# Self-attention with precomputed values in fp32r, and the first norm taken by ScalarE

**Trace summary.** One profiled execution on the slowest core, in us unless ns is written; L12 is line 12 of the kernel. 1 busy time (PEld: TensorE's weight loads), 2 busy tenths in 40 slices (PEclk: granted clock), 3 DMA queues, 4 the chain that ended last, 5 costly groups with the idle time before them and its releaser, 6 DMA issues.

```text
span 1894.2 us, 44279 instructions
## 1 busy us (share of the span) xinstructions
PE 1811.0 (96%) x14040; PEld 1358.6 (72%) x14040; DVE 1457.2 (77%) x4492; ACT 1075.5 (57%) x2440; POOL 335.6 (18%) x301
## 2 busy tenths in 40 slices
PE   5579999999999999999999999999999999999988
PEld 4457777777777777777777777777777777777766
DVE  6688777787877787877778787777887777878752
ACT  1355666555566655566655556665555665555552
POOL 2120221121122122012212102211211221220210
PEclk9789999999999999999999999999999999999999
DMA  4110111111111111011111111111101111110000
GB/s 121 24 37 26 24 47 47 47 47 33 29 32 47 47 47 46 25 24 46 47 47 47 36 34 25 47 47 47 47 27 24 44 47 47 47 39 32 14 26 25
DMA packets 205743, 75.57 MB, mean 40 GB/s; under 512 B 150273, under 2 KB 205186, under 8 KB 205714
## 3 DMA queue, kind: packets, MB, share of 16 engines
q1 hardware_dynamic: 205714, 75.21, 15.6%
HBM read 53.93 MB, written 16.78 MB: 37 GB/s over the span
## 4 chain that ended last, share of the span: by engine, by line
PE 87%; ACT 6%; DVE 4%; issue 2%; DMA 0%; SPq 0%; DVEq 0%; ACTq 0%
PE UA L1378 17%; PE UB L1378 5%; PE UB L1320 5%; PE UA L1320 5%; PE PV L1320 5%; PE TA L1345 3%; PE TB L1456 3%; PE GT L1388 3%; PE TA L1456 3%; ACT QKs L697 3%; PE TA L1285 3%; PE TA L1186 3%; PE TB L1186 3%; PE TB L1320 2%; ACT hs_all L707 2%; PE UA L1396 2%
## 5 line engine op out<-in xcount | busy, mean ns | idle before, releaser
L1378 PE MATMUL UA<-W2f,hs_all 128*128 128x256 f32 x1536 | 350.8, 381 | 11.1 <-ACT hs_all L707 8.0
L1378 PEld LDWEIGHTS UA<-W2f,hs_all 128*128 128x128 f32 x1536 | 286.5, 190 | 76.6 <-ACT hs_all L707 23.7
L1039 DVE TENSOR_TENSOR C<-qT,QKs 128x512 f32<-128x512 f32 x256 | 171.2, 689 | 95.1 <-ACT qT L716 85.3
L601 POOL TENSOR_TENSOR Ng<-HT,gnw_b 128x256 f32<-128x256 f32 x128 | 99.8, 779 | 789.6 <-ACT HT L729 789.6
L580 POOL TENSOR_TENSOR xg<-x,gnb_b 128x1024 f32<-128x1024 f32 x32 | 84.1, 2627 | 683.0 <-ACT ot L671 646.0
L1378 PE MATMUL UB<-W2f,hs_all 128*128 128x256 f32 x512 | 115.8, 379 | 0.0
L615 ACT ACTIVATE lv<-ve 128x4 f32<-128x4 f32 x95 | 19.0, 200 | 163.6 <-DVE ve L834 163.6
L1378 PEld LDWEIGHTS UB<-W2f,hs_all 128*128 128x128 f32 x512 | 95.0, 190 | 11.7
L697 ACT ACTIVATE QKs<-DD 128x512 f32<-128x512 f32 x64 | 38.3, 598 | 105.4 <-PE DD L1345 105.4
L968 DVE COPY acs<-DD 32x256 f32<-32x256 f32 x32 | 13.2, 412 | 97.1 <-PE DD L1281 97.1
L1345 PEld LDWEIGHTS TA<-xn2T,ctxT 32*128 32x128 f32 x512 | 63.3, 190 | 26.8 <-issue 24.3
(11 more groups left out here) (328 smaller groups left out, 5086.1 us busy)
## 6 DMA issues: line engine op xcount, KB each, us to landing
xin<-x SPq DMA_DIRECT2D x32, 512.0 KB, 3.5
blocks<-ctx SPq DMA_DIRECT2D x256, 64.0 KB, 1.9
vc<-ctx SPq DMA_DIRECT2D x32, 512.0 KB, 3.5
out<-ot SPq DMA_DIRECT2D x32, 512.0 KB, 2.9
Ev<-xn SPq DMA_DIRECT2D x512, 1.0 KB
hs_all<-L_ffn_W SPq DMA_DIRECT2D x4, 512.0 KB, 8.7
E<-xn SPq DMA_DIRECT2D x128, 16.0 KB
T<-tok SPq DMA_DIRECT2D x128, 8.0 KB, 1.7
```

What stands on the lines that cost most here:

```text
L601: pool.tensor_tensor(Ng[:, b, :].rearrange("p (k n) -> p k n", k=2), HT[:, b % 2, :, 0:P], gnw_b[:, :].rearrange("p (k n) -> p k n", k=2), ...
L1039: dve.tensor_tensor(C[:, b % 2, :, half], dx[hf].rearrange("p (h i) -> p h i", h=HEADS), QKs[:, b, :, half], ALU.mult)\
L1378: ins = pe.matmul(OB[b][:, 0:D], hs_all[:, k, b * S:(b + 1) * S], W2f[:, k, :], start=(i == 0), stop=(i == KH - 1))
```

**Starting point.**

| what | before |
|---|---|
| median of 3 runs | 1894.96 us |
| lowest, highest | 1893.61, 1895.69 us |
| the profiled execution, its own time | 1895.91 us |
| span of its profile | 1894.2 us |
| PE (TensorE matmul) busy | 1811.0 us, 96% |
| PEld (TensorE weight load) busy | 1358.6 us, 72% |
| DVE (VectorE) busy | 1457.2 us, 77% |
| ACT (ScalarE) busy | 1075.5 us, 57% |
| POOL (GpSimd) busy | 335.6 us, 18% |
| chain that ended last | PE 87%, ACT 6%, DVE 4%, issue 2% |
| mean granted TensorE clock | 0.987 of full |

**Task.**

```python
def layer(x, ctx):                       # per sequence: x [128, 256], ctx [128, 256]
    # 1. single-head self-attention, with a piecewise factor on the scores
    h = layernorm(x)
    q, k, v = split(h @ W_qkv + b_qkv)
    a = softmax(sps_pro(q @ k.T * SCALE))            # sps_pro: s * mult(sigmoid(s))
    x = x + (a @ v) @ W_proj + b_proj
    # 2. gated cross-attention, 8 heads of 32, decay matrix D from the gates
    h = layernorm(x)
    C = (qh @ kh.T) * D / TAU                        # keys and values are ctx
    x = x + groupnorm(C @ vh / (max(|sum C|, exp(-max_d)) + 1e-6))
    # 3. FFN, 256 -> 1024 -> 256, with low-rank additions made of 16 tokens of h
    h = layernorm(x)
    return x + gelu(h @ W1' + b1) @ W2' + b2
```

**Change tried.** Values V = xn1 times `Wvp` are computed for the coming group, together with q, in fp32r with high and low parts (three products each). The row term of the scores comes out of four more columns of the same product, in place of four VectorE reductions. Attention is then one fp32 matmul for each sequence, `attend`, the weights times V, whose result goes straight into the addition to x. The first norm's statistics and root move to the gates' place in the step, and ScalarE applies it; the moments and scales of the other two norms are taken in shared instructions. Banks of the up projection, of `qk`, of `down` and of the new pieces are assigned anew; `down(1)` is split and laced into the attention part, `turn_xn1` goes before `turn_h(3)`; x is loaded a second time into `xb`; several buffers are shared (`y`, `PT`, `xn1h`, `xn1l`).

```diff
+DV = D + 4
-        UP = UAB + [PV, TAB[1]]
-        QKB = [TAB[0], QQ, GT, DD]
+        UP = UAB + [PV, TAB[1], TAB[0], UAB[1], PV, TAB[1]]
+        QKB = [UAB[0], QQ, GT, DD]
-        OB = [UAB[0], UAB[0], UAB[1], UAB[0]]
+        OB = [UAB[0], TAB[0], GT, UAB[0]]
+        VB = [QQ, DD, UAB[1], PV]
+        XB = [TAB[1], TAB[1], UAB[0], UAB[0]]
...
# ScalarE
+            def apply_first(it):
+                act.wait_ge(nmr_ok.h, nmr_ok.at(it, 1))
...
+                for b in range(G):
+                    ins = act.activation(xn1[:, b, :], xin[:, b, :], ACT.Identity, bias=nmr[:, b:b + 1],
+                                         scale=rs[:, 0, b:b + 1])
+            def evac_xn1h(it, banks):
+                act.wait_ge(up_mm.h, up_mm.at(it, KH))
+                for c in range(KD):
+                    act.activation(xn1h[:, c, :], banks[c][:, :], ACT.Copy).then_inc(xn1h_ok.h, 1)
+            def keep_v(it):
+                act.wait_ge(rowterm_ok.h, rowterm_ok.at(it, 1))
+                for b in range(G):
+                    act.wait_ge(v_mm.h, v_mm.at(it, b + 1))
+                    act.activation(V[:, b, :], VB[b][:, 0:DV], ACT.Copy).then_inc(v_ok.h, 1)
-                def px_copy(m):
-                    act.wait_ge(px_mm.h, px_mm.at(it, m + 1))
-                    act.activation(pxT[:, m, :], TAB[m][:, :], ACT.Copy).then_inc(px_ok.h, 1)
                 if coming:
-                    evac_xn1T(it)
-                if cross:
-                    ln_root(2, it)
+                    evac_xn1h(it, (QQ, DD))
+                    keep_v(it)
+                    evac_qT(it, 0)
+                if own or cross:
+                    ln_root(slice(1 if own else 2, 3 if cross else 2), norms_ve_ok, norms_rs0_ok, it)
                 if coming:
-                    evac_qT(it, 0)
                     evac_qT(it, 1)
-                if own:
-                    ln_root(1, it)
...
# VectorE
+            def xn1_low(it):
+                dve.wait_ge(up_mm.h, up_mm.at(it, KH))
+                for c in range(KD):
+                    dve.wait_ge(xn1h_ok.h, xn1h_ok.at(it, c + 1))
+                    dve.tensor_tensor(xn1l[:, c, :], xn1T[:, c, :], xn1h[:, c, :].bitcast(F32), ALU.subtract)\
+                       .then_inc(xn1l_ok.h, 1)
-            def row_terms(it, link):
-                for b in range(G):
-                    product = (sc, band_a)[b // 2][:, (b % 2) * D:(b % 2) * D + D]
-                    ins = dve.tensor_tensor_reduce(product, xn1[:, b, :], wrow[:, :], 1.0, 0.0, ALU.mult, ALU.add,
-                                                   rowterm[:, b:b + 1])
-                link(ins)
-                dve.tensor_scalar(rowterm[:, :], rowterm[:, :], c0[:, 0:1], None, ALU.add).then_inc(rowterm_ok.h, 1)
+            def row_terms(it):
+                dve.wait_ge(v_ok.h, v_ok.at(it, 0))
+                dve.tensor_scalar(rowterm[:, :], V[:, :, D], c0[:, 0:1], None, ALU.add).then_inc(rowterm_ok.h, 1)
...
# TensorE
-            def project_q(it, m, k):
-                pe.wait_ge(xn1T_ok.h, xn1T_ok.at(it, 2))
-                ins = pe.matmul(TAB[m][:, :], A_w[:, k, m * P:(m + 1) * P], xn1T[:, k, :],
-                                start=(k == 0), stop=(k == 1))
+            def project(it):
+                pe.wait_ge(xn1h_ok.h, xn1h_ok.at(it, KD))
+                pe.wait_ge(dexp_ok.h, dexp_ok.at(it, 2 * G))
+                pe.wait_ge(HT_ok.h, HT_ok.at(it, G))
+                for b in range(G):
+                    for w in (Wvh, Wvl):
+                        for k in range(KD):
+                            pe.matmul(VB[b][:, 0:DV], xn1h[:, k, b * S:(b + 1) * S], w[:, k, :],
+                                      start=(w is Wvh and k == 0), stop=False)
+                pe.wait_ge(x2_ok.h, x2_ok.at(it, 2))
+                pe.wait_ge(ot_ok.h, ot_ok.at(it, 2))
+                for m in range(KD):
+                    for w in (Awh, Awl):
+                        for k in range(KD):
+                            pe.matmul(TAB[m][:, :], w[:, k, m * P:(m + 1) * P], xn1h[:, k, :],
+                                      start=(w is Awh and k == 0), stop=False)
+                pe.wait_ge(xn1l_ok.h, xn1l_ok.at(it, KD))
+                for b in range(G):
+                    for k in range(KD):
+                        ins = pe.matmul(VB[b][:, 0:DV], xn1l[:, k, b * S:(b + 1) * S], Wvh[:, k, :],
+                                        start=False, stop=(k == 1))
+                    ins.then_inc(v_mm.h, 1)
+                for m in range(KD):
+                    for k in range(KD):
+                        ins = pe.matmul(TAB[m][:, :], Awh[:, k, m * P:(m + 1) * P], xn1l[:, k, :],
+                                        start=False, stop=(k == 1))
+                    ins.then_inc(qT_mm.h, 1)
# in up(i)
-                    elif i >= 4:
+                    elif i == 4:
+                        pe.wait_ge(sc_ok.h, sc_ok.at(it, 1))
+                    elif i >= 5:
                         pe.wait_ge(h_ok.h, h_ok.at(it, i - 3))
# in down(b, part)
+                    if part[0] == 0 and b == 0:
+                        pe.wait_ge(QKs_ok.h, QKs_ok.at(it, 7))
...
-                def mix(m):
-                    pe.wait_ge(PT_ok.h, PT_ok.at(it, 1))
-                    for b in range(G):
-                        ins = pe.matmul(TAB[m][:, b * S:(b + 1) * S], xn1[:, b, m * P:(m + 1) * P],
-                                        PT[:, b * S:(b + 1) * S], start=True, stop=True)
-                def values(b):
-                    pe.wait_ge(px_ok.h, px_ok.at(it, 2))
-                    for k in range(KD):
-                        ins = pe.matmul(TAB[b // 2][:, (b % 2) * D:(b % 2) * D + D], pxT[:, k, b * S:(b + 1) * S],
-                                        Wvp[:, k, :], start=(k == 0), stop=(k == 1))
+                def attend(b):
...
+                    ins = pe.matmul(XB[b][:, (b % 2) * D:(b % 2) * D + D], PT[:, b * S:(b + 1) * S], V[:, b, 0:D],
+                                    start=True, stop=True)
```

More of the change, by code:

```diff
@@ L128, in build @@
     FFN = Stage(2, NG + 1)
+    NORMS = Stage(0, NG)
     ctx = ExitStack()
@@ L144, in per_step, with run @@
             return c
-        def run(engine, step, chain=None):
+        def run(engine, step, chain=None, end=NG - 1):
             for it in range(FIRST_LOOPED):
                 step(it)
-            with engine.Fori(FIRST_LOOPED, NG - 1) as it:
+            with engine.Fori(FIRST_LOOPED, end) as it:
                 step(it)
@@ L153, in run @@
                     chain.end(LOOPED)
-            for it in range(NG - 1, LAST + 1):
+            for it in range(end, LAST + 1):
                 step(it)
         ident = sb("ident", [P, P])
-        A_w = sb("A_w", [P, KD, D])
-        Wvp = sb("Wvp", [P, KD, D])
+        Awh, Awl = (sb(n, [P, KD, D], F32R) for n in ("Awh", "Awl"))
+        Wvh, Wvl = (sb(n, [P, KD, DV], F32R) for n in ("Wvh", "Wvl"))
+        wcol = sb("wcol", [P, KD])
+        nmr = sb("nmr", [P, G])
         cq = sb("cq", [P, KD])
-        wrow = sb("wrow", [P, D])
         c0 = sb("c0", [P, 1])
@@ L191, in build @@
         xin = sb("xin", [P, G, D])
+        blocks = sb("blocks", [P, 2, N])
         xn1 = sb("xn1", [P, G, D])
@@ L202, in build @@
         rinv = sb("rinv", [P, G])
-        PT = sb("PT", [P, N])
-        pxT = sb("pxT", [P, KD, N])
+        PT = sc
+        V = sb("V", [P, G, DV])
+        xb = sb("xb", [P, G, D])
         x2 = sb("x2", [P, G, D])
@@ L257, in build @@
         ot = sb("ot", [P, G, D])
[L259 to L266, removed]
+        stat = sb("stat", [P, 3, G, 6])
+        mean, half_gap, ve, lv, rs0, nt, rs = (
+            sb(n, [P, 3, G]) for n in ("mean", "half_gap", "ve", "lv", "rs0", "nt", "rs"))
         def bank(name):
@@ L360, in build @@
         PT_ok = per_step("PT_ok", SELF, 1)
-        px_ok = per_step("px_ok", SELF, 2)
+        v_ok = per_step("v_ok", COMING, G)
+        xn1h_ok = per_step("xn1h_ok", COMING, KD)
+        xn1l_ok = per_step("xn1l_ok", COMING, KD)
         em_ok = per_step("em_ok", CROSS, 1)
@@ L471, in ev_rows, with load_x @@
                           .then_inc(ev_loaded.h, 16)
+            def load_x(it):
+                sp.wait_ge(xn_ok[0].h, xn_ok[0].at(it, 1))
+                sp.dma_start(xin[:, :, :], x_g[it + 2]).then_inc(x_loaded.h, 16)
+            load_x(-1)
             def step(it):
+                if SELF.on(it):
+                    sp.wait_ge(x2_ok.h, x2_ok.at(it, 0))
+                    sp.dma_start(xb[:, :, :], x_g[it]).then_inc(xb_loaded.h, 16)
                 if FFN.on(it):
@@ L495, in step @@
                     sp.dma_start(vc[:, :, :], c_g[it]).then_inc(ctx_loaded.h, 16)
+                if not isinstance(it, int) or it + 2 < NG:
+                    load_x(it)
+                if CROSS.on(it):
+                    e_rows(it)
                 if FFN.on(it):
@@ L498, in step @@
                     sp.dma_start(o_g[it - 2], ot[:, :, :]).then_inc(stored.h, 16)
```

(218 more changed lines are left out.)

134 lines of the change are left out of this document (48 added, 86 removed).

**Outcome.** Faster: a run takes 2.5% less time than it did.

| what | before | after |
|---|---|---|
| median | 1894.43 us (4 runs) | 1848.07 us (4 runs) |
| lowest, highest | 1893.61, 1895.69 us | 1847.53, 1849.41 us |
| ratio, 95% interval | | 0.9753 [0.9742, 0.9765] |
| span of the profile | 1894.2 us | 1846.3 us |
| PE busy | 1811.0 us, 96% | 1772.4 us, 96% |

What follows compares the result with a forecast made beforehand. TensorE, busy 96%, was taken to bound the kernel. Per group 1.6 us less work plus 0.5 us of waits, less 0.3 us new wait, gave 1.8 us; times 32, 57 us, less 4 us setup: 1843 us, 8 in 10 between 1822 and 1880.

Steps and rivals of the forecast that it cites:

- its three terms: Per group: TensorE work saved about 1.6 us, waits removed 0.5 us, new wait in the step's tail 0.3 us; net 1.8 us.
- TensorE saves about 1.6 us: Per group: mix, values and fp32 q, 9.0 us, go; attend 1.7, fp32r q 2.8 and V 2.9, sum 7.4 us, come.
- I count 0.5 us: Gain per group as the up projection's fifth chunk and down(0) no longer wait for gelus; TensorE had other work under them.
- 0.3 us of new wait: Step's tail: x3's root behind ScalarE's V and q copies, xn1 low parts on VectorE, 2.4 us less TensorE work after turn_h(3).
- the chain that it feared: Step's tail through ScalarE's root for x3 and VectorE's low parts of xn1 to xn3's transposes; 0.3 us of new wait counted.
- times 32: Whole loop: the gain of 1.8 us per group, multiplied by 32 groups, was to give 57 us.
- a setup longer by 4 us: Before the loop: the setup was to grow by some 4 us, set against the loop's 57 us gain.
- VectorE is otherwise relieved: Apart from the low parts of xn1 that it gets, VectorE has less work, its statistics in the tail included; no size given.
- The strongest way to slower: 260-column matmuls run at their 188 ns weight load, V takes 4.5 us, tail waits 1 us per group: 1925 us; slower 0.07.

**Why the prediction was right, and what was mis-sized.**

The prediction said 1843 us between 1822 and 1880, by 1.8 us per group; 1848.07 us was measured, and a steady step of the loop, which does the work of one group, went from 55.88 to 54.06 us, by 1.81. The direction and the mechanism were right: TensorE's smaller work, and two waits that went. That the size per step was met so closely is luck, for its three terms were each off: 1.6 us of work, 0.5 us of waits and 0.3 us against it were predicted, and 1.25, 0.7 and none were measured, less some 0.15 us by which neighbouring pieces grew.

The main cause of the 46 us is that TensorE, which was busy 96% of the time before and holds 93% of the chain after, spends less time in each of the steps, for two reasons:

- About 1.1 us of the 1.81 is less work, as it stands in a step. Weights times xn1, then times Wvp, and q in fp32, 9.00 us of the chain, became one product with V, V in fp32r and q in fp32r, 7.75 us. With q alone put back to fp32 a step got 0.65 us longer and the kernel took 1866.58 us. The rest, 0.46 us, is the values path (5.56 us before, 4.96 after) with its slightly slower neighbours. It is worked out and not shown by a run of its own: with all the new work but the old banks a step took 54.77 us, against 55.88 before, so 1.11 less 0.65.
- About 0.7 us is two waits that went. In each step TensorE had waited for a gelu of ScalarE ahead of the fifth chunk of the up projection, and for a gelu behind ScalarE's copies of QKs ahead of `down(0)`, because the PSUM banks were still in use. With only three banks given back the kernel after took 1870.57 us, 0.70 us more per step. With the same banks changed in the kernel before it went to 1881.44 us, only 0.38 us less per step, as TensorE then waited for ScalarE further on, behind the root of the first norm. With the root moved too it took 1868.39 us, 0.74 us less per step than before, with not one matmul changed.

Step by step:

- "TensorE saves about 1.6 us": it was 1.25. V and `attend` were sized too small. A 260-column fp32r matmul took 0.49/4 = 0.122 us in the steady run, the estimate being 0.12, but the first bank took 0.60 us, and the first pair of `attend` 1.07 instead of 0.86 us, together 3.03 and 1.93 us where 2.9 and 1.7 were expected. q was right to 0.01 us.
- "I count 0.5 us" for the two waits: they gave 0.7. The prediction took about the idle time, 0.45 us per step, and left out that the matmuls behind a wait are slower: `down(0)` took 3.72 us behind its wait and 3.45 without, the up projection's chunk 1.67 and 1.59.
- "0.3 us of new wait" at the end of the step: none in the loop; TensorE was busy 648.39 of 648.70 us from 943.7 to 1592.4 us. But the chain that it feared is close behind: with the eight matmuls of xn1's high part and Wvp's low part (0.98 us) left out, only 0.36 us per step came back, and TensorE waited for the third norm.
- "times 32" and a setup longer by 4 us: only the full steps gain in full. 27 steps gave 49.8 us (26 steady ones 1.81 us each and the first 2.7), and the last three 3.5 us, 53 us in all where 57 were counted. The start lost 3.7 us and the very end, which the prediction left out, 1.7 us. These 3.7 us too many and the 1.7 us of the end, less 0.3 us by which the start was cheaper than counted, are the 5 us between 1843 and 1848.
- "VectorE is otherwise relieved": true (1331.0 against 1457.2 us busy), and worth little by itself, since TensorE waited for it nowhere in the steady loop, before or after. What the prediction didn't price is the attention part. There the heads' products need VectorE's results and the transposes of xn1 need ScalarE's, and TensorE needs other work meanwhile. With the laced `down(1)` put back behind `turn_h(3)` the kernel took 1877.16 us, 1.24 us more per step, two thirds of the gain.
- The strongest way to slower, 260-column matmuls held up by their 188 ns weight loads: it did not come. (Its 1925 us does not follow from its own terms: 1 us per group and the longer setup give about 1931 us, or 1915 with the 0.5 us of the two waits taken off.) The loads of V are still 188 to 191 ns each, and the matmuls follow each other every 0.122 us, so consecutive loads overlap each other and the matmuls. The Trainium skill says in TensorE: Matmul & The Clock Gate, section Back-to-back issue gap, that the spacing is set by both operations, pipelined. It measures about 131 ns for 512 columns in such a stream, and gives N / 2.4 + 2.5 ns for an isolated matmul, which is 111 ns for 260 columns and 216 ns for 512. At a granted clock of 1.00 the trace has 122 and 233 ns: 10% and 8% above the isolated figures, and for 512 columns far above the 131 ns, which does not hold for these fp32r matmuls.

**What to carry to other kernels.**

On a kernel in which one engine is busy 96% of the time, the few per cent that are not can show in the chain as operations of another engine, and here they cost more than their idle time; look first whether another PSUM bank frees them, as this costs no work. Work that is taken away may have been covering another engine's latency: see that other work stands in its place, or the gain can turn into a wait. Multiply a gain per step by the full steps alone, and price the start and the end apart.

**What the runs showed of the hardware that was not expected.**

A wait costs TensorE more than the idle time that the trace shows. Sixteen fp32 instructions of 256 columns took 3.72 us behind a wait of 0.23 us and 3.45 us without. With V's eight low-weight matmuls left out, four transposes took 0.65 us behind a wait and 0.44 without. With three banks given back, which brings two waits into each step, the step grew by 0.70 us, of which 0.45 us is idle time. That the first weight load, of some 190 ns, is then exposed is an argument, and no run here isolates it.

fp32 pays by columns, with 0.43 us for a product of 256 columns and 0.86 us for one of 512, and fp32r with three products comes out a little cheaper: 3 x 0.233 = 0.70 us for the 512 columns. The Trainium skill says in FP8 and Floating Point Precision, section TensorE Precision Notes, that true fp32 makes four passes through the array. With one pass for each fp32r product, which is an estimate, that would make three against four, 0.75; the trace has 0.70/0.86 = 0.81, so it agrees in direction and roughly in size.
